# Sum passes of a four-layer graph network: four pairs to a PSUM bank, and a gather ring of sixteen regions

## The edit

Four pairs in a bank, selections two banks ahead, sixteen regions.

A bank of PSUM now holds the sums of four pairs, side by side, and seven banks are used in turn. TensorE counts `p_summed` once for each bank. VectorE builds the selections of a whole bank, two banks ahead of the adds, in fourteen buffers: the four of before, eight new ones in `more`, and two in the state memory. The ring has sixteen regions and lies in the memory of `xT` and `t1`, which are idle in these passes. Room for region k is the bank that holds the last pair of region k-16. The loop of VectorE and TensorE has seven banks, or 28 pairs, in a turn. VectorE reads its tables twice for each bank, eight entries each time, instead of once for four pairs.

```diff
-TILE_RING = 2 * REGIONS
+TILE_RING = 4 * REGIONS
-PAIR_TURNS = PAIRS // REGIONS
+PER_BANK = 4
+SUM_BANKS = 7
+PICKS = 14
+MORE_PICKS = 8
+PICKED_AHEAD = 2
+BANKFULS = PAIRS // PER_BANK
+SUM_TURNS = BANKFULS // SUM_BANKS
...
-        xT = sb("xT", [P, NP])
-        t1 = sb("t1", [P, ACC_BLOCKS * Q_W])
+        states = sb("states", [P, NP + ACC_BLOCKS * Q_W])
+        xT, t1 = states[:, 0:NP], states[:, NP:]
...
-                    link(dve.tensor_scalar(room_at[:], region_reach[:, 0:TILE_REGIONS - TILE_RING], 1.0, None, ALU.add))
+                    link(dve.tensor_scalar(room_at[:], region_reach[:, 0:TILE_REGIONS - TILE_RING], float(PER_BANK), None, ALU.add))
+                    link(dve.tensor_scalar(room_at[:], room_at[:], PER_BANK.bit_length() - 1, None, ALU.logical_shift_right))
...
-                        rooms = by_step(pool, room_at, k - TILE_RING, min(TILE_RING, TILE_REGIONS - k), PAIRS, 1)
+                        rooms = by_step(pool, room_at, k - TILE_RING, min(ROOMS_READ, TILE_REGIONS - k), BANKFULS, 1)
                     pool.wait_ge(p_summed, rooms.pop(0))
...
-                ring = sb(f"{name}_ring", [P, TILE_RING, GROUP, D], F32, tmp)
-                slots = ring[:].rearrange("p r u f -> p (r u f)")
-                def sums(k):
-                    return psum[:, k, 0:D]
+                slots = states[:, 0:TILE_RING * GROUP * D]
+                ring = slots.rearrange("p (r u f) -> p r u f", u=GROUP, f=D)
+                more = sb(f"{name}_select", [P, MORE_PICKS, GROUP, P], F32, tmp)
+                left = states[:, TILE_RING * GROUP * D:(TILE_RING + PICKS - REGIONS - MORE_PICKS) * GROUP * D].rearrange(
+                    "p (k u f) -> p k u f", u=GROUP, f=P)
+                def sums(bank, q):
+                    return psum[:, bank, q * D:(q + 1) * D]
...
-                        def pick(s, k, column):
-                            at_least(dve, p_summed, s - (REGIONS - 1))
+                        def pick_bankful(j, bank):
+                            at_least(dve, p_summed, j - PICKED_AHEAD)
+                            columns = by_step(dve, pick_row, j * (2 * PER_BANK), 2 * PER_BANK, TILE_REGIONS * GROUP)[1::2]
+                            for q in range(PER_BANK):
+                                column = columns[q].with_bounds(min_val=0, max_val=(TILE_REGIONS - 1) * GROUP)
+                                pick(j * PER_BANK + q, (bank * PER_BANK + q) % PICKS, column)
+                        def add_bankful(j, bank):
+                            blocks = by_step(dve, pick_row, j * (2 * PER_BANK) + 2, 2 * PER_BANK, TILE_REGIONS * GROUP)[0::2]
+                            dve.wait_ge(p_summed, j + 1)
+                            for q in range(PER_BANK):
+                                at_least(dve, p_added, j * PER_BANK + q)
+                                to = acc[:, bass.ds(blocks[q].with_bounds(min_val=0, max_val=BLOCKS) * ACC_W, D)]
+                                dve.tensor_tensor(to, to, sums(bank, q), ALU.add).then_inc(p_added, 1)
                         def body(i):
-                            entries = by_step(dve, pick_row, (i * REGIONS + 1) * 2, 2 * REGIONS, TILE_REGIONS * GROUP)
-                            for k in range(REGIONS):
-                                s = i * REGIONS + k
-                                to_block, column = entries[2 * k], entries[2 * k + 1]
-                                if not (last and k == REGIONS - 1):
-                                    pick(s + 1, (k + 1) % REGIONS, column.with_bounds(min_val=0, max_val=(TILE_REGIONS - 1) * GROUP))
-                                dve.wait_ge(p_summed, s + 1)
-                                dve.tensor_tensor(to, to, sums(k), ALU.add).then_inc(p_added, 1)
+                            for bank in range(SUM_BANKS):
+                                if not (last and bank >= SUM_BANKS - PICKED_AHEAD):
+                                    pick_bankful(i * SUM_BANKS + bank + PICKED_AHEAD, (bank + PICKED_AHEAD) % SUM_BANKS)
+                                add_bankful(i * SUM_BANKS + bank, bank)
...
-                            entries = by_step(pe, sum_row, i * (2 * REGIONS), 2 * REGIONS, TILE_RING * GROUP * D)
-                            for k in range(REGIONS):
-                                s = i * REGIONS + k
-                                pe.wait_ge(p_selected, s + 1)
-                                pe.wait_ge(p_landed, needs.with_bounds(min_val=1, max_val=TILE_REGIONS))
-                                at_least(pe, p_added, s - (REGIONS - 1))
+                            for bank in range(SUM_BANKS):
+                                j = i * SUM_BANKS + bank
+                                entries = by_step(pe, sum_row, j * (2 * PER_BANK), 2 * PER_BANK, TILE_RING * GROUP * D)
+                                at_least(pe, p_added, (j - (SUM_BANKS - 1)) * PER_BANK)
+                                for q in range(PER_BANK):
+                                    needs, at = entries[2 * q], entries[2 * q + 1]
+                                    pe.wait_ge(p_selected, j * PER_BANK + (q + 1))
+                                    pe.wait_ge(p_landed, needs.with_bounds(min_val=1, max_val=TILE_REGIONS))
+                                    for u in range(GROUP):
+                                        ins = pe.matmul(sums(bank, q), picked((bank * PER_BANK + q) % PICKS)[:, u, :], rows,
+                                                        start=u == 0, stop=u == GROUP - 1)
                                 ins.then_inc(p_summed, 1)
```

More of the change, by code:

```diff
@@ L37 @@
 TILE_REGIONS = -(-TILES // GROUP)
-TILE_RING = 2 * REGIONS
-TILE_TURNS = TILE_REGIONS // TILE_RING
+TILE_RING = 4 * REGIONS
 TILE_ROWS = 125
@@ L42 @@
 PAIRS = TILE_REGIONS + BLOCKS - 1
-PAIR_TURNS = PAIRS // REGIONS
+PER_BANK = 4
[5 more added lines that the diff above has]
+SUM_TURNS = BANKFULS // SUM_BANKS
 PAIR_K, PAIR_C = PAIRS // 2, 2
-assert PAIRS == PAIR_TURNS * REGIONS == PAIR_K * PAIR_C
+assert PAIRS == SUM_TURNS * SUM_BANKS * PER_BANK == PAIR_K * PAIR_C and SUM_BANKS * PER_BANK % PICKS == 0
 PADDED = STEPS + GROUP
@@ L860, in program @@
         loaded = count()
+        ROOMS_READ = 2 * REGIONS
         sum_row = sum_plan[:].rearrange("a s e -> a (s e)")
@@ L892, in sum_pass, with picked, bank_turns @@
             with ExitStack() as tmp:
-                ring = sb(f"{name}_ring", [P, TILE_RING, GROUP, D], F32, tmp)
-                slots = ring[:].rearrange("p r u f -> p (r u f)")
-                def sums(k):
-                    return psum[:, k, 0:D]
-                def pair_turns(eng, body):
+                slots = states[:, 0:TILE_RING * GROUP * D]
[3 more added lines that the diff above has]
+                    "p (k u f) -> p k u f", u=GROUP, f=P)
+                def picked(s):
+                    if s < REGIONS:
+                        return select[:, s, :, :]
+                    s -= REGIONS
+                    return more[:, s, :, :] if s < MORE_PICKS else left[:, s - MORE_PICKS, :, :]
+                def sums(bank, q):
+                    return psum[:, bank, q * D:(q + 1) * D]
+                def bank_turns(eng, body):
                     body(0)
-                    with eng.Fori(1, PAIR_TURNS - 1) as i:
+                    with eng.Fori(1, SUM_TURNS - 1) as i:
                         body(i)
-                    body(PAIR_TURNS - 1)
+                    body(SUM_TURNS - 1)
                 with block(name, p_landed, p_selected, p_summed, p_added) as b:
@@ L922, in _, with pick @@
                     def _(dve):
-                        def pick(s, k, column):
-                            at_least(dve, p_summed, s - (REGIONS - 1))
+                        def pick(s, slot, column):
                             dve.scalar_tensor_tensor(
-                                out=select[:, k, :, :], in0=dst_all[:, bass.ds(column, GROUP)].unsqueeze(2).broadcast_to([P, GROUP, P]),
+                                out=picked(slot), in0=dst_all[:, bass.ds(column, GROUP)].unsqueeze(2).broadcast_to([P, GROUP, P]),
@@ L927, in pick @@
                                 scalar=pair_start[:, bass.ds(s, 1)], in1=iota_row[:].unsqueeze(1).broadcast_to([P, GROUP, P]),
                                 op0=ALU.subtract, op1=ALU.is_equal).then_inc(p_selected, 1)
-                        def body(i):
-                            last = isinstance(i, int) and i == PAIR_TURNS - 1
-                            entries = by_step(dve, pick_row, (i * REGIONS + 1) * 2, 2 * REGIONS, TILE_REGIONS * GROUP)
-                            for k in range(REGIONS):
-                                s = i * REGIONS + k
-                                to_block, column = entries[2 * k], entries[2 * k + 1]
-                                if not (last and k == REGIONS - 1):
-                                    pick(s + 1, (k + 1) % REGIONS, column.with_bounds(min_val=0, max_val=(TILE_REGIONS - 1) * GROUP))
-                                dve.wait_ge(p_summed, s + 1)
```

(33 more changed lines are left out.)

## What the kernel has to compute

```python
# layer 1
m = jax.nn.relu(x[src])
agg = jax.ops.segment_sum(m, dst, num_segments=N)
...
# layer 2
for _ in range(N_STEPS):            # 4
    trans = jnp.einsum('nd,tod->tno', h, W_edge) + b_edge[:, None, :]
    msg = trans[etypes, src]
    a = jax.ops.segment_sum(msg, dst, num_segments=N)
    h = _gru_cell(a, h, W_ih, W_hh, b_ih, b_hh)
```

## The kernel as it stood

| what | value |
|---|---|
| time before, median of 3 runs | 12465.03 us (12452.8 to 12473.96) |
| span of the profiled execution, from the first to the last instruction | 12433.7 us |
| GpSimd (POOL) busy | 6378.4 us, 51% |
| TensorE matmul (PE) busy | 6625.2 us, 53% |
| VectorE (DVE) busy | 4969.4 us, 40% |
| ScalarE (ACT) busy | 2217.8 us, 18% |
| the first sum pass, by the first and last gather issued | 5824.7 to 6741.6 us |
| the other four, likewise | 6895.7 to 10997.7 us |

### Its profile

The page is one execution under the profiler, slowest core; times in us unless marked ns, Lnnn a source line. Parts: engine busy times, 40 slices in busy tenths (PEclk is TensorE's granted clock), DMA queues, the critical chain, the costliest instruction groups (busy, mean ns, idle before and its releaser), DMA issues. The chain is left out here.

```text
span 12433.7 us, 154586 instructions
## 1 busy us (share of the span) xinstructions
PE 6625.2 (53%) x36192; PEld 5643.9 (45%) x36193; DVE 4969.4 (40%) x11746; ACT 2217.8 (18%) x4249; POOL 6378.4 (51%) x6364
## 2 busy tenths in 40 slices
PE   4555687555687555686334333533533343355555
PEld 3555674555574555674333232333323333334443
DVE  4444664444674444673223221322312232235555
ACT  1222453222453222452000000000000000011111
POOL 2555432555432555431664566366366636625553
PEclk6777898777798777797556665655755575577777
DMA  2333321333331333330111211111111111112221
GB/s 78 112 113 114 101 85 51 113 111 113 97 90 47 113 113 115 99 89 20 45 45 32 72 45 45 57 45 45 53 50 45 44 59 45 45 39 78 77 77 56
DMA packets 698397, 893.93 MB, mean 72 GB/s; under 512 B 148418, under 2 KB 443212, under 8 KB 698131
## 3 DMA queue, kind: packets, MB, share of 16 engines
q0 software_dynamic: 198368, 429.61, 13.5%
q1 hardware_dynamic: 498474, 461.96, 11.8%
q10 hardware_dynamic: 1416, 0.86, 0.0%
HBM read 698.72 MB, written 193.14 MB: 72 GB/s over the span
## 5 line engine op out<-in xcount | busy, mean ns | idle before, releaser
L851 POOL DMA_INDIRECT l_sums_ring<-table_typed,tile_idx x2512 | 2482.8, 988 | 1773.3 <-issue 727.3
L960 PE MATMUL psum<-l_sums_ring,select 128*128 x7840 | 1669.2, 393 | 3039.8 <-DVE acc L941 1086.8
L821 POOL DMA_INDIRECT acc<-table_x,index x2016 | 2045.3, 1015 | 2166.5 <-DVE index L816 1541.0
L960 PEld LDWEIGHTS psum<-l_sums_ring,select 128*128 128x128 f32 x7840 | 1513.3, 293 | 3198.5 <-issue 3195.3
L941 DVE TENSOR_TENSOR acc<-acc,psum 128x128 f32 x980 | 280.5, 286 | 3179.6 <-remote 2414.8
L1078 PE MATMUL psum<-ident,select 128*128 128x128 f32 x2016 | 435.4, 355 | 1493.1 <-ACT l_scores_mixT L1018 507.6
L1053 DVE TENSOR_TENSOR acc<-l_scores_key,psum 128x512 f32<-128x512 f32 x504 | 345.9, 686 | 1776.8 <-ACT l_scores_key L1026 1331.8
L1078 PEld LDWEIGHTS psum<-ident,select 128*128 128x128 f32 x2016 | 295.5, 180 | 1569.1 <-issue 947.7
L821 POOL DMA_INDIRECT l_pass_ring<-table_kv,index x672 | 675.5, 1005 | 635.5 <-issue 264.4
L851 POOL DMA_INDIRECT l_sums_ring<-table_x,tile_idx x628 | 618.2, 984 | 634.6 <-ACTq L78 335.0
L925 DVE SCALAR_TENSOR_TENSOR select<-dst_all,pair_start,iota_row 128x512 f32<-128x512 f32 x980 | 732.5, 748 | 524.8 <-issue 407.9
(11 more groups left out here) (343 smaller groups left out, 10753.4 us busy)
## 6 DMA issues: line engine op xcount, KB each, us to landing
acc<-in_edge_attr_dram SPq DMA_DIRECT2D x2016, 64.0 KB
rows_dram<-l_scores_mixT SPq DMA_DIRECT2D x504, 256.0 KB
l_values_ring<-rows_dram SPq DMA_DIRECT2D x504, 256.0 KB
table_typed<-l_rows_rows SPq DMA_DIRECT2D x40, 1024.0 KB, 4.3
l_sums_ring<-table_typed,tile_idx POOLq DMA_INDIRECT x2512
acc<-table_x,index POOLq DMA_INDIRECT x2016
l_pass_ring<-table_kv,index POOLq DMA_INDIRECT x672
table_x<-l_rows_rows SPq DMA_DIRECT2D x40, 256.0 KB, 2.3
```

The source lines that it names most:

```text
L821: pool.indirect_dma_start(out=ring[:, at, u, :], out_offset=None, in_=table, in_offset=bass.IndirectOffsetOnAxis(ap=index[:, at % REGIONS, ...
L851: pool.indirect_dma_start(out=ring[:, k % TILE_RING, u, :], out_offset=None, in_=table, in_offset=at).then_inc(gathered[k % REGIONS], 16)
L960: ins = pe.matmul(sums(k), select[:, k, u, :], rows, start=u == 0, stop=u == GROUP - 1)
```

## Timing with the edit

The edit hardly moved the run time (-0.28%).

| | before | after |
|---|---|---|
| time, median of 6 executions each | 12469.49 us | 12431.61 us |
| ratio after to before | | 0.9972, 95% interval 0.9962 to 0.9982 |
| span of the profiled execution | 12433.7 us | 12449.6 us |
| first pass: from the first gather's start to the last one's end | 917.8 us | 906.6 us |
| mean of the five passes, likewise | 918.9 us | 907.3 us |

The kernel is 38 us faster, 0.3%; 555 us had been forecast. By the traces a pass got 11.6 us shorter up to its last gather and 5.4 us longer behind it: 6.2 us net, 31 us in five passes. Outside the passes the trace after is 47 us longer, 28 us of it ahead of the first gather, so its span isn't shorter. The two spans are of one execution each and differ less than single executions of one kernel do.

What follows compares the result with a forecast made beforehand. The prediction took GpSimd's gathers to bound the sum passes, with room waits on top: 12465 - 580 (room waits) + 25 (late last bank, longer loops) = 11910 us, between 11,850 and 12,130 us.

Steps and rivals of the forecast that it cites:

- Who sets the pace: Five sum passes: GpSimd sets the pace with 3,140 gathers, 1.28 us each, which the change leaves alone.
- 580 us of room waits: GpSimd in the sum passes: 549.0 + 31.4 = 580.4 us of waits for room in the ring should go.
- Its price of a pair: Work behind a region, on VectorE: 0.75 us for a selection and 0.29 us for an add, per pair; called small.
- The other way that the prediction named: Sums late because landings are noted in lumps; 580 us stay, coarser counts and table reads add: about 12,550 us; slower, chance 0.07.
- The slack: Ring of sixteen regions: room asked for is 32 gathers older, 41 us more slack; a bank's count returns at most three pairs.
- The selections ahead and the banks: Selections made two banks ahead take VectorE out of TensorE's path, but that path doesn't set the pace.
- The 25 us allowed for late adds and longer loops: Each sum pass: last bank added only when whole, and longer loop bodies to load; estimated 5 us a pass, 25 in all.

## Review

### Why the prediction was wrong

**The main cause.** The sum passes were, and are, bound by TensorE, which comes down to a tenth of its pace or less (the crawl) under the steady stream of GpSimd's indirect gathers. A change that gives GpSimd more room gains little where room is made by an engine that gets most of its work done when GpSimd stops. With the wait for room taken away altogether the kernel was not 500 us faster but slower by 5.7% (13161 us beside 12459 us): in the first pass TensorE started 276 matmuls in 775 us under the gathers and 1210 in the 206 us behind them. With as many bytes brought by plain DMAs the crawl was gone, and the kernel took 9446 us.

**Who sets the pace: the step that failed.** The prediction said that GpSimd sets the pace with its gathers, that its 580 us of room waits come on top of that, and that the work behind a region is small. Its price of a pair had VectorE's 0.75 and 0.29 us in it and none of TensorE's, whose matmuls seemed to take 2 us a pair by modelled ends. Yet an add was in view ahead of which VectorE had sat idle for 11.68 us, waiting for its sum: the add's matmuls end at 6184.2 us by the trace, and the sum was done at 6201.36 us. That wait was read as a delay that slack would hide. It was TensorE's rate. Slack hides a delay; it doesn't raise a rate. Of the 580 us, 514 stayed. The other way that the prediction named also kept the 580 us, but by landings noted late, in lumps; the pairs seen to crawl in the trace after had landed and been selected, so that reason isn't what it shows.

**The slack.** The prediction counted 32 gathers, 41 us, of added slack. The ring did become that much deeper, and GpSimd's stops fell from 232 to 91, each longer. But depth alone, with all else as before, left the stops' sum where it was (587 us) and made the kernel 76 us slower, since TensorE enters the end of each pass with more pairs to do: 35.4 us from the last gather to the last add instead of 14.2 us.

**The selections ahead and the banks.** The prediction held them to be off the path. They are what gained: with the ring put back at eight regions the ratio to the kernel before was 0.9961 (0.9949 to 0.9973), against 0.9972 for the whole change. Which of the two gained isn't shown apart. The likely reason: before, in the time that a stop of GpSimd gives, TensorE did one pair after another only as fast as VectorE handed it one selection between two adds; with eight selections ready it had 58 matmuls, seven pairs, in 9 us where the trace before has 41 in a stretch of 12 us. This last reading is from the two traces and wasn't tried by itself.

**The end of a pass.** The 25 us allowed for late adds and longer loops came from no row, and their size was right by luck: the stretch behind the last gather grew by 5.4 us, from 14.2 to 19.6 us, in each of five passes, 27 us. But it was the depth of the ring that put it there: with banks and a ring of eight regions the stretch was 9.4 us, and with the deep ring alone 35.4 us.

**What in a gather slows TensorE** is settled in part. With plain DMAs of as many bytes to the same places TensorE did 4.9 matmuls per us where ScalarE's queue started them and 4.7 where GpSimd's did (321 and 334 us in the first pass instead of about 907), and beside gathers of rows in order it crawled as beside the others (504.6 us of stops). So it isn't the landing in SBUF, nor GpSimd's making of DMAs as such, nor scattered rows, nor the ring's addresses, since the crawl was there too when the gathers landed in other memory. The indirect instruction remains, but it isn't enough by itself. In the kernel before, another layer's passes have the same instruction, 60 times in 100 us, and TensorE did 342 matmuls beside it. There GpSimd pauses for over 1 us after mostly 8 or 12 gathers; in the first sum pass before it issued up to 44 without a pause. And without the wait for room, the crawl went on for 25 us behind the last of 628 gathers. So something seems to pile up while gathers come one behind the other; no run tried it. What piles up, whether the reading of the index has a part in it, and why TensorE then goes in steps of 0.7 us, is open.

The Trainium skill's page "SBUF — State Buffer", section "SBUF: two separate sides", states that DMA and engine ports of SBUF are apart, so that neither slows the other, and that "PE, ACT, and DVE's dedicated pair never wait on anyone". The plain DMAs agree: 122 and 126 GB/s landed beside matmuls at 4.7 and 4.9 per us. Beside the gathers, with 48 GB/s landing, there were 0.36 matmuls per us. No run shows at which place TensorE waited then, so the rows don't tell whether a port of SBUF had a part in it.

### What to carry to other kernels

Before slack is bought, ask whether the late engine is late by a delay or by its rate: a producer that stops again and again for room, in front of a consumer whose recorded ends lie far ahead of the waits that they release, may have a slow consumer, however idle it looks. A run in which the producer waits for nothing tells it at once: here its consumer started 45 of 196 pairs beside the gathers. And a deeper ring ahead of a consumer that is bound by its rate leaves more to do when the producer is done.

### What the runs showed of the hardware

TensorE crawled beside a steady stream of GpSimd's indirect gathers: weight loads and matmuls went one at a time, 0.7 us or a multiple from one to the next, with a gather issued about every 1.25 us. Some 6 matmuls per us came back, mostly 3 to 5 us behind the last gather of a stretch of 24 to 40 gathers, and 25 us behind the last of 628. Another layer of the kernel before (first line), with pauses between its gathers, doesn't crawl as the first sum pass does (second line; per engine PE, PEld, DVE, ACT and POOL busy us and count, then clock, DMA share and GB/s):

```profile
2200.00:2300.00 100.00, 54.80 (x342) 52.34 (x343) 43.45 (x87) 22.96 (x43) 60.49 (x60) 0.77 0.39 116
6100.00:6200.00 100.00, 37.35 (x184) 33.84 (x183) 20.28 (x43) 0.00 (x0) 68.95 (x70) 0.59 0.18 46
```

The crawl didn't begin with the gathers: in the first pass before, the adds of the first two pairs started 0.6 us behind the start of their last matmul, that of the third pair 4 us and that of the fourth 21 us behind it, some 30 us into the gathers. The granted clock sank with TensorE's work: without the wait for room it was 0.50, the level of 1.2 GHz, throughout the crawl, and 0.99 in the 180 us of full pace behind it.
